# A transformer block on one core: the comparison of the down weights moves from VectorE to GpSimd in batch 0

### What does this kernel compute?

```python
x = L0_attn_x                                   # (4, 512, 512) float32
h = _layernorm(x) * (1 + ca) + sa
x = x + ga * attention(h)                       # 32 heads, causal softmax
h = _layernorm(x) * (1 + cb) + sb
x = x + gb * ffn(h)

def _bitlinear(x, w):                           # w_gate, w_up (1376 x 512), w_down (512 x 1376)
    scale = jnp.mean(jnp.abs(w))
    q = jnp.round(jnp.clip(w / (scale + EPS), -1.0, 1.0))
    deq = q * scale
    return x @ deq.T
...
    gate = _bitlinear(hidden_states, w_gate)
    up = _bitlinear(hidden_states, w_up)
    inter = gate * up
    out = _bitlinear(inter, w_down)
```

### Which lines change?

In batch 0 GpSimd does the comparison of the piece of group g as the first thing of its work of that group, once the combination of group g-1 has been done (the buffer `below_p` is the same). VectorE's `ternary_down` keeps the combination, at its old place, and waits for `below_done`. Whole diff:

```diff
--- before.py
+++ after.py
@@ -626,8 +626,20 @@
                 pool.affine_select(out=edge, in_=edge, compare_op=ALU.is_ge, fill=0.0, base=0,
                                    pattern=[[0, 2], [1, P]], channel_multiplier=-1).then_inc(sel_done, 1)
 
+            def below_down(g):
+
+                q = IC * D // G
+                raw = down_raw[:].rearrange("p a b -> p (a b)")[:, g * q:(g + 1) * q]
+                if g == 0:
+                    pool.wait_ge(su_bit, 10)
+                else:
+                    pool.wait_ge(tern_done, ONE + g)
+                pool.tensor_scalar(below_p[:], raw, bit[:, 22:23], None, ALU.is_lt).then_inc(below_done, 1)
+
             def batch(b, with_next, first):
                 for g in range(G):
+                    if first:
+                        below_down(g)
                     past(b, g, 0, 0)
                     past(b, g, 0, 1)
                     if g + 2 < G:
@@ -1231,8 +1243,6 @@
 
                 q = IC * D // G
                 raw, w = (a[:].rearrange("p a b -> p (a b)")[:, g * q:(g + 1) * q] for a in (down_raw, down_w))
-                dve.wait_ge(tern_done, ONE + g)
-                dve.tensor_scalar(below_p[:], raw, bit[:, 22:23], None, ALU.is_lt).then_inc(below_done, 1)
                 dve.wait_ge(below_done, ONE + g + 1)
                 dve.scalar_tensor_tensor(w, raw, bit[:, 19:20], below_p[:], ALU.is_gt,
                                          ALU.subtract).then_inc(tern_done, 1)
```

### Where does the old version spend its time?

One profiled execution on the slowest core, in us unless ns is written; L12 is line 12 of the kernel. 1 busy time (PEld: TensorE's weight loads), 2 busy tenths in 40 slices (PEclk: granted clock), 3 DMA queues, 4 the chain that ended last, 5 costly groups with the idle time before them and its releaser, 6 DMA issues.

```text
span 1110.8 us, 18636 instructions
## 1 busy us (share of the span) xinstructions
PE 1032.5 (93%) x5904; PEld 690.0 (62%) x5904; DVE 665.6 (60%) x1917; ACT 458.1 (41%) x848; POOL 386.5 (35%) x436
## 2 busy tenths in 40 slices
PE   4758999989999999999999999999999999999897
PEld 3525555554876666664777566664777666664685
DVE  2566788794755566674735566664735666653422
ACT  1444554531421455551432365652332465550421
POOL 2123564430220555640220555550211555640101
PEclk9769999889999999999999999999999999999999
DMA  9693432410020421220021322210010421210000
GB/s 287 247 262 80 126 83 70 145 42 1 10 30 17 89 58 31 59 78 1 10 30 22 86 49 40 56 49 32 10 29 10 96 53 35 58 39 1 11 1 38
DMA packets 32498, 68.58 MB, mean 62 GB/s; under 512 B 4520, under 2 KB 7592, under 8 KB 31312
## 3 DMA queue, kind: packets, MB, share of 16 engines
q1 hardware_dynamic: 30096, 58.45, 21.1%
q10 hardware_dynamic: 2304, 8.91, 2.4%
HBM read 37.71 MB, written 4.21 MB: 38 GB/s over the span
## 4 chain that ended last, share of the span: by engine, by line
PE 50%; issue 12%; POOL 2%; DMA 2%; DVE 2%; ACT 1%; SPq 0%; POOLq 0%; ACTq 0%; DVEq 0%
PE ps L1060 8%; PE ps L873 6%; PE ps L897 5%; PE ps L864 5%; PE ps L898 5%; PE ps L905 5%; PE ps L899 5%; PE ps L912 4%; PE ps L1087 4%; PE ps L960 2%; DMA raw<-st 1%; POOL h_lo L466 1%; DMA qh<-mrow_sb 1%; PE ps L880 1%; DVE inter L1310 0%
## 5 line engine op out<-in xcount | busy, mean ns | idle before, releaser
L1207 DVE CUSTOM_DVE_ANT_0 ps<-ps,mask 128x512 f32<-128x512 f32 (+3 forms) x512 | 236.9, 522 | 103.5 <-PE ps L873 97.1
L732 ACT ACTIVATE pts<-ps 128x512 f32<-128x512 f32 (+2 forms) x384 | 197.2, 524 | 124.3 <-PE ps L899 117.1
L626 POOL TENSOR_SCALAR_AFFINE_SELECT pts<-pts 128x256 f32<-128x256 f32 x256 | 102.5, 411 | 233.2 <-ACT pts L732 232.7
L897 PE MATMUL ps<-qh,k_hi 128*128 128x512 f32 (+2 forms) x384 | 175.3, 457 | 4.6 <-DMA qh<-mrow_sb 1.9
L617 POOL TENSOR_TENSOR ql<-raw,qh 96x1024 fp32r<-96x1024 f32 x64 | 152.8, 2408 | 31.7 <-ACT qh L719 31.7
L898 PE MATMUL ps<-qh,k_lo 96*128 96x512 f32 (+2 forms) x384 | 139.8, 364 | 0.0
L899 PE MATMUL ps<-ql,k_hi 96*128 96x512 f32 (+2 forms) x384 | 138.8, 362 | 0.0
L873 PE MATMUL ps<-k_hi,qh 96*128 96x512 f32 (+3 forms) x512 | 119.6, 338 | 9.5 <-ACT qh L719 7.1
L960 PE MATMUL ps<-g_sb,ut_sb 128*128 128x512 f32 x256 | 112.7, 594 | 2.6 <-DVE ut_sb L1225 2.6
L873 PEld LDWEIGHTS ps<-k_hi,qh 96*128 96x128 f32 x512 | 87.0, 192 | 38.6 <-issue 20.8
L864 PE MATMUL ps<-qnT,wq_sb 128*128 128x512 f32 x192 | 104.2, 633 | 5.6 <-DVE bit L1345 2.6
(11 more groups left out here) (153 smaller groups left out, 1559.1 us busy)
## 6 DMA issues: line engine op xcount, KB each, us to landing
raw<-st SPq DMA_DIRECT2D x96, 256.0 KB, 4.2
wo_g<-wo ACTq DMA_DIRECT2D x8, 1024.0 KB, 4.6
x_sb<-x SPq DMA_DIRECT2D x4, 1024.0 KB, 5.3
stage<-wmod SPq DMA_DIRECT2D x2, 2048.0 KB, 14.0
x_res<-x SPq DMA_DIRECT2D x4, 1024.0 KB, 5.2
out<-ut_sb SPq DMA_DIRECT2D x16, 256.0 KB, 2.0
gate_raw<-wg SPq DMA_DIRECT2D x1, 2752.0 KB, 11.0
up_raw<-wu SPq DMA_DIRECT2D x1, 2752.0 KB, 15.1
```

The lines of the kernel that those rows point to most:

```text
L732: act.activation(p_of(kc, h0, nh), ps_of(kc, nh, i % 3), ACT.Exp, scale=SCALE).then_inc(e_done, 1)
L897: pe.matmul(o, k_hi[:, k], qh[:, h0:h0 + nh, kc * P:], start=True, stop=False)
L1207: dve.tensor_tensor_reduce(ps[:, bank, off:off + n], ps[:, bank, off:off + n], mask[:, S - n:S], 1.0, NEG, ALU.add, ALU.max, mt[:, h * TC ...
```

### How long did it take before?

| | before |
|---|---|
| median of 3 runs | 1109.76 us (1109.63 to 1110.13) |
| profiled execution | 1112.67 us, its span 1110.8 us |
| busy over the span: PE, DVE, ACT, POOL | 93%, 60%, 41%, 35% |
| period of a middle group, batch 0 (150.57 to 171.25 us) | 20.68 us |
| period of a middle group, batch 1 (405.63 to 423.66 us) | 18.03 us |
| TensorE clock granted, 210 to 215, 215 to 220, 235 to 240, 240 to 245 us | 0.69, 0.62, 0.58, 0.73 |
| TensorE clock granted, 97 to 187 us | 1.00 |

### Faster or slower?

Faster: a run takes 1.5% less time than it did.

| | before | changed |
|---|---|---|
| median | 1109.95 us | 1093.79 us |
| lowest to highest of 4 runs | 1109.63 to 1110.57 us | 1091.88 to 1095.84 us |
| profiled execution's span | 1110.8 us | 1093.0 us |
| busy over the span: PE, DVE, ACT, POOL | 93%, 60%, 41%, 35% | 94%, 59%, 42%, 37% |

The ratio is 0.9854 with a 95% interval of 0.9833 to 0.9875: 16.2 us faster. The two profiles are of executions of 1112.67 us and 1094.81 us, 2.7 us and 1.0 us above these medians, so their spans differ by more, 17.8 us.

The account below looks back on a forecast made before the run. TensorE was taken to set the pace in batch 0's groups, waiting on VectorE. Waits of 8.5 + 1.6 us and 0.4 us in group 7 gave 10.5 us, slips perhaps 1 us more: 1098 us, range 1093.5 to 1102.5.

Parts of the forecast that it names:

- The collision: VectorE, batch 0: comparison and combination each held until a GpSimd subtraction ends; combination then needs 2.4 to 2.9 us.
- The way to a slower end: Combination held through both subtractions, GpSimd's comparison well over 4 us, masked scores late: about 1114 us; chance of slower 0.03.
- GpSimd's side: The comparison of 704 columns runs after GpSimd's subtractions, takes 1 to 2 us and fits into 4.01 us idle.
- The waits: TensorE, batch 0: later maxima come about 2.4 us earlier, so waits of 8.5 + 1.6 us go.
- 0.4 us for the last group: Group 7: about 0.4 of TensorE's 1.9 us wait before the product of value and output weights goes.
- slips that the profile does not list: Unlisted slips between pipelined matmuls on TensorE may give another 1 us.
- The clock: Stretches of lower clock after the waits, 0.58 to 0.73 between 210 and 245 us, may shorten; no size given.

### Why the prediction of a gain was right, and why it was too small

The main cause of the measured 16.2 us is that VectorE reaches its second half of maxima 2.6 us earlier in a group of batch 0 (2.69 us after the first half instead of 5.33 us), so that TensorE no longer waits for them. Before, TensorE waited 8.5 us for the transposes of maxima and 1.6 us before scores; after the change neither wait is in the profile. When VectorE repeated the comparison at its old place while GpSimd did it as well, the waits came back at 8.5 and 1.6 us and the kernel took 1110.78 us against 1110.12 us before.

**The collision was read rightly.** The prediction said that the comparison (2.41 us) and the combination (2.96 us) are long because each is held until one of GpSimd's two subtractions ends, and that the combination, now alone, would take over the comparison's wait, 2.4 to 2.9 us. It took 2.77 us. The way to a slower end that it named, a combination held through both subtractions, did not come about: the two subtractions took 5.36 us together. Undisturbed, in the last group, comparison and combination took 0.58 and 0.95 us. The comparison left on VectorE, but put between the two rotations where GpSimd runs no subtraction, took 0.77 us, and the kernel 1093.98 us: as fast as when GpSimd compared. What the change removes is thus not 0.6 us of VectorE's work, but one of two meetings with a subtraction. The subtractions pay a little: the pair took 4.71 us in batch 1, where no piece of down weights meets it, 5.01 us before and 5.36 us after. The Trainium skill, in "SBUF — State Buffer", section "Who interferes with whom", says that a VectorE instruction with two SBUF inputs contends with a GpSimd instruction that reads SBUF, and that the one that comes first keeps the shared port pair for its whole length. The trace agrees for the combination, with 2.77 us against 0.95 us undisturbed.

**GpSimd's side was read rightly, at the upper end.** The estimate was 1 to 2 us for the comparison, in 4.01 us of idle time; it took 2.04 us, and 1.54 us stayed idle in a middle group, 0.7 us in the last two. The Trainium skill, in "Perfetto Trace Analysis", section "Optimizing Scalar/DVE Operations", warns that offloading between these two engines might not help, as they share a port. Here it helped, since the new instruction stands behind the subtractions, in GpSimd's idle time, and the maxima that VectorE reduces beside it take what they took before (0.46 us for 256 columns).

**The waits were slightly undersized.** The sum took 8.5 + 1.6 us for the listed waits, 0.4 us for the last group, and 1 us in all for slips that the profile does not list. The period of a middle group fell from 20.65 to 19.14 us, thus by 1.5 us, of which 1.2 us was the listed wait and 0.3 us such slips, most of them right around the wait. Without the lower clock all the waits and slips of the batch make an estimated 12.6 us: 1.46 + 6.06 + 2.36 us up to group 5, 2.45 us in group 6 (19.34 us with its waits but at full clock, as the kernel with only the first five comparisons moved had it, and 16.89 us without them) and 0.3 us in group 7. The prediction had 11.5 us.

**The clock was left out of the sum, and this is the step that missed.** The prediction only said that the stretches of lower clock after the waits "may shorten". In the profile of before TensorE's granted clock was 0.66 from 210 to 220 us, and 0.79 and 0.87 in the two stretches of 10 us from 230 us on, each time after waits of 0.8 and 1.2 us (and 1.9 us more the second time); the level within those spells is the lower of the two, 1.2 instead of 2.4 GHz (0.50 from 212.5 to 218 us), and a matmul of 384 columns took 0.52 instead of 0.34 us. In the changed kernel the clock was 1.00 from 100 to 250 us. The transfers do not tell the two apart: the DMA share from 210 to 220 us was 0.41 in both. Group 6 with the same two waits took 21.79 us at 0.66, 20.79 us at 0.83 (both engines comparing) and 19.34 us at 1.00 (only the first five moved). Between these two profiled executions the clock is thus worth 2.45 us in group 6 (21.79 us less 19.34 us) and 2.8 us in group 7 (3.12 us less 0.3 us of shorter wait): 5.2 us, which with 12.6 us makes the 17.8 us between the spans. Between the medians, 16.2 us apart, 3.6 us are left for it. So 11.5 us were forecast, the waits and slips gave some 1.1 us more, and the clock the rest. The measured 1093.79 us lies 0.3 us inside the range of 1093.5 to 1102.5 us; as single executions took 1091.88 to 1095.84 us, that it fell inside is in part luck.

**What stays open.** The sizes of the two parts are read from profiles, and the clock of a stretch varies between executions; the one profiled of the kernel before was 2.7 us slower than the median. No run takes the lower clock away and leaves all the waits, so its share is not shown by an experiment of its own. With only the last three comparisons moved the clock there was 1.00 and the kernel was 7.0 us faster (4.9 to 9.1), of which the waits and slips of these groups are 5.1 us by the figures above, which leaves 1.9 us (-0.2 to 4.0) for the clock; with only the first five moved it was 8.9 us faster (5.7 to 12.2), against 7.5 us of waits and slips. The two add up to 15.9 us, but their intervals are too wide to fix the clock's share. The first 100 us and everything after the groups of batch 0 differed by +2.4 and -2.3 us between the two profiles; the first came with a lower clock (0.67 instead of 0.83 between 80 and 90 us). It is not due to GpSimd's first comparison, which stands there too: with that comparison in the same place the stretch took 103.2, 101.4 and 98.4 us in three kernels, against 100.7 us before. No run here explains why either part differs.

### What carries over to other kernels?

When an instruction takes several times what it takes elsewhere in the same kernel, lay the timelines of VectorE and GpSimd side by side: it may be held by the other engine's instruction, and its price is then a matter of its place, not of its size. Moving it to a moment where both engines are quiet is worth as much as handing it over, here 16 us either way. When short waits of TensorE go, look at the granted clock of the stretch behind them and give it a term of its own in the sum, with a range down to nothing, as it varies between executions.

### What did the runs show of the hardware that was not expected?

- The same comparison of 128 x 704 elements took 0.58 us on VectorE undisturbed, 2.41 us when it met a GpSimd subtraction of two SBUF operands, and 2.04 us on GpSimd: with the time that it is held, it took longer on VectorE than on GpSimd.
- VectorE's instruction got its turn between two subtractions that follow each other without a pause: the held combination ended 2.77 us after its start, while the pair of subtractions took 5.36 us in all.
- TensorE's clock fell at 212.5 us to the lower level (matmuls of 384 columns went from 0.34 to 0.52 us) after single waits no longer than 1.22 us; in the kernel with only the first five comparisons moved the same two waits came at the same place in the work, and in the execution profiled it did not fall.
